# Padding TensorE's partial weights to full rows and columns, and moving the precision of an expert layer

## The edit

All weights of matmuls with fewer than 128 rows or columns, except the router's, get zeros up to 128: the pooling projection (32 columns), its scores (32 rows), the expert mask (8 rows), the bias of the second layer (16 rows), and the one-hot that is turned (16 columns). The tiles that stand against them are padded too. In groups 0 and 1 the first expert layer becomes one fp32 matmul of the raw weights and the raw `hT`; their high and low parts of `hT` are no longer made. In groups 2 and 3 the low part of `hT` moves from VectorE to GpSimd. VectorE's two value units of group 3 are split: unit 0 goes ahead of the routing of group 2, unit 2 stays behind it.

```diff
...
@@ -70,6 +70,8 @@
         def bank(name):
             return ctx.enter_context(nc.psum_tensor(name, [P, 512], F32))
+
+        ROUNDED = (2, 3)
         place = {"at": (nc.sbuf_base + 63) // 64 * 64}
...
@@ -489,9 +492,8 @@
             sp.wait_ge(down_done, B * UNITS)
             sp.dma_start(w1_raw[:, :], moe_w1).then_inc(ld_f, 16)
             sp.dma_start(w2_sb[:, :], moe_w2).then_inc(ld_f, 16)
-            for k in range(2):
-                sp.dma_start(b2_sb[k * E:(k + 1) * E, :], moe_b2).then_inc(ld_f, 16)
-            sp.dma_start(big_raw[0:E, :], big).then_inc(ld_f, 16)
+            sp.dma_start(b2_sb[:, :], moe_b2).then_inc(ld_f, 16)
+            sp.dma_start(big_raw[:, :], big).then_inc(ld_f, 16)
             sp.dma_start(x2_all[:, 0:LAST * T].rearrange("p (b c) -> p b c", c=T),
                          x2_dram[:, 0:LAST, :]).then_inc(ld_x2, 16)
             for g in range(GROUPS):
@@ -643,6 +645,8 @@
             query_states(LAST, last=True)
             for _ in range(4):
                 scores()
+            pool.wait_ge(cen_ready, B)
+            nc.gpsimd.memset(onehot[:, :], 0.0).then_inc(onehot_clear, 1)
             pool.wait_ge(w1_hi_done, 1)
             nc.gpsimd.tensor_tensor(w1_lo[:, :], w1_raw[:, :], w1_hi[:, :].bitcast(F32), ALU.subtract).then_inc(w1_lo_done, 1)
             scores()
@@ -679,6 +683,14 @@
                 pool.wait_ge(h_step, 2 * g + 1)
                 nc.gpsimd.tensor_tensor(rows4(hn, g), rows4(hn, g), row4(R_B1), ALU.add).then_inc(h_step, 1)
+            def h_low_part(g):
+
+                pool.wait_ge(hT_done, g + 1)
+                pool.wait_ge(hT_hi_done, ROUNDED.index(g) + 1)
+                c = slice((g % 2) * GC, (g % 2 + 1) * GC)
+                nc.gpsimd.tensor_tensor(hT_lo[:, c], hT[:, c], hT_hi[:, c].bitcast(F32),
+                                        ALU.subtract).then_inc(hT_lo_done, 1)
+
             def base(g):
                 pool.wait_ge(ld_x2, 16)
@@ -701,11 +713,13 @@
             values(2)
             scale_h(1)
             values(3)
+            h_low_part(2)
             scale_h(2)
             pool.wait_ge(x2n_done, B)
             nc.gpsimd.tensor_copy(x2_all[:, LAST * T:B * T], x2n[:, :]).then_inc(x2_kept, 1)
             for g in range(GROUPS):
                 base(g)
+            h_low_part(3)
             scale_h(3)
             for g in range(GROUPS - 1):
                 finish(g)
@@ -792,12 +806,12 @@
                                              scale=g[:, j:j + 1]).then_inc(rstd_step, 1)
                 if n == 10 and last:
-                    act.wait_ge(ld_f, 80)
+                    act.wait_ge(ld_f, 64)
                     nc.scalar.activation(w1_hi[:, :], w1_raw[:, :], ACT.Copy).then_inc(w1_hi_done, 1)
                 if n == 13:
                     act.wait_ge(pre_ready, b)
-                    nc.scalar.activation(atT[0:A, :], r2[0:A, 0:T], ACT.Tanh,
-                                         bias=small_sb[0:A, 0:1]).then_inc(at_done, 1)
+                    nc.scalar.activation(atT[:, :], r2[:, 0:T], ACT.Tanh,
+                                         bias=small_sb[:, 0:1]).then_inc(at_done, 1)
                     act.wait_ge(x2t_ready, b)
                     nc.scalar.activation(x2n[:, :], r1[:, 0:T], ACT.Copy).then_inc(x2n_done, 1)
                 if n == 17:
@@ -898,7 +912,7 @@
                     act.wait_ge(fpre_ready, E * (g - 1))
                 c = slice((g % 2) * GC, (g % 2 + 1) * GC)
-                for dst, done in ((hT, hT_done), (hT_hi, hT_hi_done)):
+                for dst, done in ((hT, hT_done), (hT_hi, hT_hi_done))[0:2 if g in ROUNDED else 1]:
                     nc.scalar.activation(dst[:, c], r1[:, :], ACT.Identity, bias=col[:, C_BT1:C_BT1 + 1],
                                          scale=col[:, C_G1:C_G1 + 1]).then_inc(done, 1)
@@ -913,7 +927,7 @@
             def onehot_copy(g):
                 act.wait_ge(ohT_ready, g + 1)
                 c = slice((g % 2) * GC, (g % 2 + 1) * GC)
-                nc.scalar.activation(ohT_r[0:2 * E, c], r2[0:2 * E, :], ACT.Copy).then_inc(ohT_done, 1)
+                nc.scalar.activation(ohT_r[:, c], r2[:, :], ACT.Copy).then_inc(ohT_done, 1)
             def gelu_table():
@@ -928,8 +942,8 @@
                                      bias=col[:, C_B1 + e:C_B1 + e + 1]).then_inc(gelu_done, 1)
             merge_exponentials()
-            nc.scalar.activation(b2_hi[0:2 * E, :], b2_sb[0:2 * E, :], ACT.Copy).then_inc(b2_hi_done, 1)
-            nc.scalar.activation(big_r[0:E, :], big_raw[0:E, :], ACT.Copy).then_inc(big_done, 1)
+            nc.scalar.activation(b2_hi[:, :], b2_sb[:, :], ACT.Copy).then_inc(b2_hi_done, 1)
+            nc.scalar.activation(big_r[:, :], big_raw[:, :], ACT.Copy).then_inc(big_done, 1)
             values_copy(0)
             normal_h(0)
             h_copy(0)
...
@@ -1439,15 +1453,9 @@
             def b2_low():
                 dve.wait_ge(b2_hi_done, 1)
-                vec.scalar_tensor_tensor(out=b2_parts[0:2 * E, :], in0=b2_hi[0:2 * E, :].bitcast(F32),
-                                         scalar=const[0:2 * E, K_LOW:K_LOW + 1], in1=b2_sb[0:2 * E, :],
+                vec.scalar_tensor_tensor(out=b2_parts[:, :], in0=b2_hi[:, :].bitcast(F32),
+                                         scalar=const[:, K_LOW:K_LOW + 1], in1=b2_sb[:, :],
                                          op0=ALU.mult, op1=ALU.add).then_inc(b2_parts_done, 1)
-
-            def h_low_part(g):
-                dve.wait_ge(hT_hi_done, g + 1)
-                dve.wait_ge(hT_done, g + 1)
-                c = slice((g % 2) * GC, (g % 2 + 1) * GC)
-                vec.tensor_tensor(hT_lo[:, c], hT[:, c], hT_hi[:, c].bitcast(F32), ALU.subtract).then_inc(hT_lo_done, 1)
             def route(g):
@@ -1479,7 +1487,10 @@
                 if g >= 1:
                     dve.wait_ge(ohT_ready, g)
-                vec.tensor_tensor(onehot[:, :].rearrange("p (t x e) -> p t x e", x=2, e=E),
+                if g == 0:
+                    dve.wait_ge(onehot_clear, 1)
+                live = onehot[:, :].rearrange("p (t c) -> p t c", c=P)[:, :, 0:2 * E]
+                vec.tensor_tensor(live.rearrange("p t (x e) -> p t x e", x=2),
                                   v3.unsqueeze(2).broadcast_to((P, GT, 2, E)),
                                   r_max[:, :].unsqueeze(2).unsqueeze(3).broadcast_to((P, GT, 2, E)),
                                   ALU.is_equal).then_inc(onehot_done, 1)
@@ -1537,7 +1548,6 @@
             attention_out(0)
             s1 = softmax(1)
             s2 = softmax(2)
-            h_low_part(0)
             route(0)
             b2_low()
             softmax_norm(1, *s1)
@@ -1545,18 +1555,16 @@
             softmax_norm(2, *s2)
             attention_out(1)
             s3 = softmax(3)
-            h_low_part(1)
             route(1)
             values(2)
             take_sum(0)
             softmax_norm(3, *s3)
             attention_out(2)
-            h_low_part(2)
+            values(3, [0])
             route(2)
-            values(3)
+            values(3, [2])
             take_sum(1)
             attention_out(3)
-            h_low_part(3)
             route(3)
             second_norm(0)
             second_norm(1)
@@ -1714,14 +1722,14 @@
                         old_sums(0, 4, LAST)
                 if n == 12 and not middle:
                     pe.wait_ge(x2_done, b)
-                    mmul(r2[0:A, 0:T], projw[:, WPOOL:WPOOL + A], x2T[:, :], start=True, stop=True).then_inc(pre_ready, 1)
+                    mmul(r2[:, 0:T], projw[:, WPOOL:WPOOL + P], x2T[:, :], start=True, stop=True).then_inc(pre_ready, 1)
                     for j in range(JT):
                         last = nc.tensor.transpose(r1[:, j * P:(j + 1) * P], x2T[:, j * P:(j + 1) * P], ident[:, :])
                     last.then_inc(x2t_ready, 1)
                 if n == 13:
                     fill(pb, 1)
                     pe.wait_ge(at_done, b)
-                    mmul(r0[:, 0:T], nv_rep[0:A, :], atT[0:A, :], start=True, stop=True).then_inc(s_ready, 1)
+                    mmul(r0[:, 0:T], nv_rep[:, :], atT[:, :], start=True, stop=True).then_inc(s_ready, 1)
                 if n == 15:
                     if isinstance(pb, int):
                         old_sums(1, 0, LAST)
@@ -1853,7 +1861,8 @@
             def turn_h(g):
                 if g >= 1:
                     pe.wait_ge(hT_done, g)
-                    pe.wait_ge(hT_hi_done, g)
+                    if g - 1 in ROUNDED:
+                        pe.wait_ge(hT_hi_done, ROUNDED.index(g - 1) + 1)
                 on_act = sum(NORMAL_ACT[:g])
                 for i in ((2, 0, 3, 1) if NORMAL_ACT[g] < GT else range(GT)):
@@ -1878,8 +1887,7 @@
             def turn_onehot(g):
                 pe.wait_ge(onehot_done, g + 1)
                 for i in range(GT):
-                    last = nc.tensor.transpose(r2[0:2 * E, i * P:(i + 1) * P], onehot[:, i * 2 * E:(i + 1) * 2 * E],
```

(36 more changed lines are left out.)

## The computation

```python
x = x + attn(cond(x, ...))            # 9 experts of width 512, retention, gate
...
attn_in = tanh(x @ W1 + b1)           # W1: 128 x 32
scores = attn_in @ v                  # v: 32
p = softmax(where(mask, scores, NEG_INF))
pooled = (p @ hidden) / cnt           # 256 x 256 for each batch
...
# self-attention with 16 heads over the 8 batches of a position, then:
h = _layernorm(x + attn_out, ln1_g, ln1_b)
flat = h.reshape(-1, C)
logits = flat @ router_w.T + router_b
_, top_i = top_k(softmax(logits), 2)
assign = max(top_i, axis=-1)
for e in range(8):
    he = gelu(flat @ w1[e].T + b1[e])
    oe = he @ w2[e].T + b2[e]
    out = where((assign == e)[:, None], oe, out)
return _layernorm(h + out, ln2_g, ln2_b)   # added to x
```

## Where the time went without the edit

| | us |
|---|---|
| median of 3 runs | 590.24 |
| range of the runs | 589.57 to 590.73 |
| the profiled execution | 587.19 |
| its span in the trace | 585.4 |
| TensorE matmuls (PE) busy | 553.4 |
| VectorE (DVE) busy | 468.6 |
| ScalarE (ACT) busy | 282.4 |
| GpSimd (POOL) busy | 258.4 |

### Its profile

One profiled execution on the slowest core, in us unless ns is written; L12 is line 12 of the kernel. 1 busy time (PEld: TensorE's weight loads), 2 busy tenths in 40 slices (PEclk: granted clock), 3 DMA queues, 4 the chain that ended last, 5 costly groups with the idle time before them and its releaser, 6 DMA issues.

```text
span 585.4 us, 11155 instructions
## 1 busy us (share of the span) xinstructions
PE 553.4 (95%) x3906; PEld 497.6 (85%) x3906; DVE 468.6 (80%) x904; ACT 282.4 (48%) x527; POOL 258.4 (44%) x238
## 2 busy tenths in 40 slices
PE   9899999999999999999999999999989999997994
PEld 8889898989998998999888988988966868775763
DVE  3797978788898879888888988798878798757575
ACT  6676355635554644555364435534623142652341
POOL 2755304041424413371626264435579733884122
PEclk9999999999999999999999999999999999998998
DMA  8910000100100110011011001203550000000001
GB/s 297 371 57 1 1 2 20 45 1 27 54 0 0 36 63 0 18 40 59 0 54 70 10 0 54 90 0 107 170 204 7 1 1 1 0 2 1 0 20 54
DMA packets 16585, 28.33 MB, mean 48 GB/s; under 512 B 1434, under 2 KB 11050, under 8 KB 16562
## 3 DMA queue, kind: packets, MB, share of 16 engines
q1 hardware_dynamic: 16562, 28.04, 14.0%
HBM read 22.40 MB, written 5.64 MB: 48 GB/s over the span
## 4 chain that ended last, share of the span: by engine, by line
PE 61%; DVE 19%; issue 11%; POOL 5%; DMA 1%; ACT 1%; DVEq 1%; SPq 0%; POOLq 0%; ACTq 0%
PE pu L308 5%; PE pu L310 5%; PE pu L309 5%; PE pg L308 4%; POOL state L538 4%; DVE state L1061 4%; PE pg L310 4%; PE pg L309 4%; PE acc L308 3%; DVE h_lo L1016 3%; PE acc L309 3%; PE acc L310 3%; PE r L1912 3%; PE acc L1912 3%; PE pu L1904 2%
## 5 line engine op out<-in xcount | busy, mean ns | idle before, releaser
L1031 DVE SCALAR_TENSOR_TENSOR hidden<-hidden,coef,pu 128x512 f32<-128x512 f32 x144 | 106.0, 740 | 60.0 <-PE pu L310 34.5
L827 ACT ACTIVATE hidden<-pg 128x512 f32<-128x512 f32 x144 | 85.3, 598 | 118.1 <-PE pg L310 109.7
L1016 DVE TENSOR_TENSOR h_lo<-hidden,h_hi 128x512 fp32r<-128x512 f32 x134 | 127.6, 954 | 0.9
L538 POOL TENSOR_TENSOR state<-state,qT 128x512 f32<-128x512 f32 x31 | 42.4, 1368 | 131.0 <-DVE state L1061 131.0
L742 ACT ACTIVATE h_hi<-hidden 128x512 fp32r<-128x512 f32 x120 | 75.2, 627 | 42.5 <-DVE hidden L1031 42.5
L308 PE MATMUL pg<-x_hi,w_hi 128*128 (+1 forms) x270 | 81.2, 301 | 0.0
L308 PE MATMUL acc<-h_hi,w_hi 128*128 128x256 f32 x268 | 78.9, 295 | 2.4 <-DVE h_lo L1016 2.4
L308 PE MATMUL pu<-x_hi,w_hi 128*128 (+1 forms) x270 | 77.9, 288 | 0.5 <-DVE hidden L1031 0.5
L309 PE MATMUL pu<-x_lo,w_hi 128*128 (+1 forms) x270 | 76.3, 283 | 0.0
L310 PE MATMUL pu<-x_hi,w_lo 128*128 (+1 forms) x270 | 76.3, 283 | 0.0
L310 PE MATMUL pg<-x_hi,w_lo 128*128 (+1 forms) x270 | 76.3, 282 | 0.0
(11 more groups left out here) (302 smaller groups left out, 1258.4 us busy)
## 6 DMA issues: line engine op xcount, KB each, us to landing
qkvp_scratch<-stage SPq DMA_DIRECT2D x7, 512.0 KB, 2.6
att<-qkvp_scratch SPq DMA_DIRECT2D x2, 1536.0 KB, 7.1
w_raw_third<-experts SPq DMA_DIRECT2D x2, 768.0 KB, 6.6
w_raw_fourth<-experts SPq DMA_DIRECT2D x2, 768.0 KB, 6.7
w_raw<-experts SPq DMA_DIRECT2D x2, 768.0 KB, 6.4
kq<-qkvp_scratch SPq DMA_DIRECT2D x2, 768.0 KB, 4.9
kq<-qkvp_scratch SPq DMA_DIRECT2D x2, 640.0 KB, 4.2
x_sb<-xT SPq DMA_DIRECT2D x9, 128.0 KB, 2.9
```

The lines of the kernel that those rows point to most:

```text
L538: nc.gpsimd.tensor_tensor(s, s, qT[:, :].unsqueeze(1).broadcast_to((P, 2, T)), ALU.mult).then_inc(qs_done, 1)
L827: nc.scalar.activation(hidden[:, s:s + 2 * T], pg[n % 2][:, :], ACT.Silu).then_inc(silu_done, 1)
L1016: vec.tensor_tensor(h_lo[:, s:s + 2 * T], hidden[:, s:s + 2 * T], h_hi[:, s:s + 2 * T].bitcast(F32), ALU.subtract).then_inc(lo_done, 1)
L1031: vec.scalar_tensor_tensor(out=hidden[:, s:s + 2 * T], in0=hidden[:, s:s + 2 * T], scalar=coef[:, bass.ds(b * NE + n // 2, 1)], in1=pu[n % ...
```

## Expected

From 485 us on TensorE was taken to set the pace. Gains and losses of 7.5 + 1 + 0.7 + 4.9 - 3.4 - 1.5 = 9.2 us gave a forecast of 581 us, range 576 to 586.5.

## On the chip

New time over old: 0.9614, so faster.

The changed kernel takes 567.45 us (566.36 to 568.53, four runs) against 590.33 us: a ratio of 0.9614, 95% interval 0.959 to 0.9638.

A forecast was written before the change was run, and what follows sets the result against it.

The forecast's parts named there:

- The masks: Mask matmuls on TensorE: full rows remove 0.2, perhaps 0.3 us for each of 32 masks, 7.5 us gained.
- the rival under which the time would grow to 593 us: Mask's 0.42 us comes from changing matmul kinds, padding gives nothing, fp32 costs 6.4 us; chance of slower 0.05.
- The pooling: Pooling projection and scores (32 columns, 32 rows): padding may give 1 us more over eight batches.
- The first layer in fp32: Expert layer, groups 0 and 1: one fp32 matmul replaces three, 0.2 us more for 16 experts, 3.4 us lost.
- the 0.7 that the forecast had booked: VectorE loses the low parts; the first of them saves 0.7 us on the path.
- The value units and the clock: Group 3: value unit 0 done early ends TensorE's 2.41 us wait and the lower clock behind it (2.5), 4.9 us.
- The give-back: Groups 2 and 3: faster TensorE meets the one-hot chain sooner, as routing keeps about 3.2 us; 1.5 us lost.

The follow-up runs named there:

- the first four experiments: Changed kernel with mask on 8 rows (577.72 us), mask on 96 rows (567.13), pooling scores on 32 rows (571.95); kernel before with the padding alone (570.53).

## Review

### Why the prediction was wrong: the right mechanism at half its size

**Main cause.** The time fell from 590.33 to 567.45 us mainly because matmuls whose weights fill 32 rows or fewer no longer stand between matmuls of 128 rows. Padding alone, with everything else of the change undone, gave 570.53 us beside 589.0: 18.5 us. Two places carry it. With only the 32 masks put back on 8 rows the changed kernel took 577.72 us, 10.3 us more. With only the eight pooling scores back on 32 rows it took 571.95, 4.5 us more. Those two together are 14.8 of the 22.9 us.

**The masks, mis-sized.** The forecast saw the mask's load start late and called it a stall for a partial tile. It counted the stall ahead of the mask (0.2 us) and "perhaps" one behind it, and put it all at 7.5 us; undoing the masks alone cost 10.3 us. There are two stalls: the mask took 0.42 us for 0.23, and the second layer behind it 1.09 us for 0.89. That is 0.40 us a mask, and 0.2 where the mask waits for the one-hot anyway. The prediction used the 1.09 us as the price of the second layer itself; it held a stall too. The timeline of the weight loads in the kernel before shows it, right behind the mask's load:

```profile
517.24 0.18 PEld L1904 LDWEIGHTS pu<-ohT_r,big_r 8*128 8x128 f32 x1 [0.36 <-issue]
517.67 0.97 PEld L1912 LDWEIGHTS r<-w_sb,he 128*128 128x128 f32 x8 [0.25 <-issue]
```

**A threshold in the rows.** With 96 rows in the mask the kernel took 567.13 us, as with 128. With 8 rows followed by the bias on 16 the bias came through without a stall (0.40 us for four), and with 128 rows behind the 8 it took 0.59. So the cost belongs to a change between two kinds of row count. It doesn't come from the kind of matmul (the rival under which the time would grow to 593 us): with the rows alone put back, all kinds being the same, the 10.3 us were back. The Trainium skill, page "TensorEngine Tiling (Array Packing)", section "Tiling Modes", lists 32, 64 and 128 rows as modes and says that changing the mode drains TensorE. The traces agree: 8 and 16 rows act as one kind, 8 and 32 rows stall beside 128, and 96 do not. That the array is drained is the page's word; what the traces show is a load that isn't fetched ahead: it starts together with its matmul in the kernel before, and 0.23 us ahead of it in the changed one. 64 rows weren't tried.

**The pooling, the term that failed worst.** It was put at 1 us, from a mean of 426 ns a record. The record's own length hides the stall, since records overlap. By starts, the stretch over the scores took 0.84 us before and 0.37 after: 0.47 us in each of seven batches. In the last one it was 0.1 us, so 3.4 us in all. Besides, TensorE's waits for VectorE's copy of the turned probabilities fell from 2.2 to 0.2 us in sum, and for its low parts from 2.4 to 1.4. In batch 5 two low parts stand ahead of that copy. The second took as long as before (1.92 and 1.94 us). The first took 1.59 us before, beside a GpSimd product that had started at 359.17 us, and 0.68 us after, when it ran ahead of that product. With the scores back on 32 rows the wait for the copy was 1.7 us again. That the overlap with GpSimd slows VectorE is read from these records and wasn't tested by a run of its own. The last pooled product started 6.4 us earlier. With the scores back on 32 rows it started 4.6 us later again, so the scores bring 4.6. The rest is left to the projection (32 columns against 128; from its start to the next expert matmul 0.75 us before, 0.68 after, 0.6 us over eight batches) and to those waits.

**The first layer in fp32.** Forecast as a loss of 3.4 us, at 0.2 us for 16 experts. On TensorE it was 0.17 (0.86 us for 0.69), 2.7 us. With groups 0 and 1 split again the kernel took 566.79 us, the same time. The split form needs the low part ahead of the first matmuls. In the profiled execution it cost 1.5 us at the front of the layer: 0.6 by VectorE's own path, about the 0.7 that the forecast had booked, and 1.0 by a lower clock (an estimate from this trace): it was granted at 0.50 from 472 to 475 us, behind 1.05 us of standing for the low part, and ten filling matmuls took 3.88 us there. The forecast had no term for the clock at this place.

**The value units and the clock.** Forecast: 4.9 us, 2.41 for the wait and 2.5 for the clock. The wait fell to 0.18 us. In the kernel before, TensorE stood from 535.0 to 537.4 us, and from 537.4 to 544 its granted clock was 0.50 to 0.52, the 1.2 GHz level; in the changed kernel it was 1.00 over that stretch of the layer, the 2.4 GHz level. The same work, from this turn to the first matmul behind the projection, took 6.70 us before (537.41 to 544.11) and 3.34 after (524.99 to 528.33). Of the 3.4 us some 0.5 are the mask's stalls, so the clock's part was 2.9. With the two value units together again the kernel took 573.08 us, 5.6 us more, and the traces give 2.2 + 2.9 = 5.1, so this step of the sum was about right. But a wait of the same kind didn't always lower the clock: with the units together, 3.51 us of standing in one execution were followed by full clock. With the padding alone, 3.10 us likewise, at 569.95 us in all. And 1.05 us of standing at 476 us in the kernel before left the clock full, while the same 1.05 us at 470 us, with groups 0 and 1 split in the padded kernels, were followed by 0.50. What decides it stays open.

**The give-back.** 1.5 us were booked because a faster TensorE would meet routing sooner. It did not: TensorE waits for the one-hot's copy by ScalarE twice, 1.4 us in sum, exactly as before, and nowhere for the routing of groups 2 and 3. In group 2 VectorE began to route at 517.30 us, 0.63 us idle and with no low part ahead of it, and had the one-hot at 520.49, while TensorE came to turn it at 520.93. With the low parts on VectorE and the padding in place, the routing of group 3 did hold TensorE, for 0.3 us: the chain there ran over VectorE from 538.4 to 543.3 us.

**What doesn't add up to the digit.** 18.5 us for padding and 3.1 for the rest are 21.6 of 22.9; the two differences were measured beside 589.0 and 590.33 us. Single undoings overlap: the order alone is worth 5.6 us in the changed kernel, but all that isn't padding only 3.1. In the profiled executions both are 3.2 us (569.94 and 569.95 us against 566.73), so the gap between 5.6 and 3.1 lies in executions without a trace, and its cause stays open. The mean granted clock was 0.983 to 0.991 in the executions of the kernel before that were timed beside the first four experiments, and 0.994 to 0.997 in those of the changed kernel, so clock is part of the difference, also where no trace was kept. The padding's 18.5 us hold more than stalls: in its profiled execution the clock stayed full behind the wait for the values, where the kernel before lost 2.9 us. Whether that comes from the padding or from chance isn't shown.

### What to carry to other kernels

A small weight in a stream of full ones costs twice, at its own load and at the next one. Read it from start to start across both neighbours, not from its record's length, and pad its rows with zeros if it stands alone. Neighbouring small ones of the same kind share the cost, and 96 rows needed no padding. Once TensorE is faster, look for the engine whose work was timed to its old pace; here the wait for the values hung on the order of two units of VectorE.

### What the runs showed that was not expected

- A matmul of 8 rows between matmuls of 128 costs 0.40 us beyond its own 0.23, more than itself; one of 96 rows costs nothing extra.
- Weights of 16 columns turned in TensorE cost the same as 128 (0.44 or 0.45 us for four), so no such price was seen on columns there. The pooling projection's 32 columns cost 0.07 us a batch.
- TensorE's standing times of 2.41, 3.10 and 3.51 us at the same place: the granted clock fell to 0.50 behind the first, in the kernel before, and stayed at 1.00 behind the two longer ones in the executions that were profiled. Behind only 1.05 us of standing it fell to 0.50 in two traces and stayed at 1.00 in a third, and ten filling matmuls took 3.88 us where it fell.
